# Attention and experts in one block, with semaphore waits in place of the border and of GpSimd's last drain

### What is the reference?

```python
x = x + attention(layernorm(x), ctx, ctx, W_q, W_k, W_v, b_v, W_o, b_o)   # 16 heads of 16, j < i kept
# experts, on xt = layernorm(x) as 2048 rows
scores = softmax(xt @ wg)
topv, topi = top_k(scores, 2); topv = topv / sum(topv)
pos = place of the token among those of its expert;  valid = pos < 512
disp[topi, pos] += xt * valid                   # [8, 512, 256]
h = relu(disp @ w1 + b1)                        # [8, 512, 1024]
y = h @ w2 + b2                                 # [8, 512, 256]
x = x + sum_k(topv * valid * y[topi, pos])
```

### What was edited?

Both functions now build into one block, opened once with `no_gpsimd_drain=True`. The stores into `xn_rows` are awaited by GpSimd ahead of its first gather, where SyncE awaited them at the end of the first block. A new semaphore `table_read` tells GpSimd and TensorE that the indices are made and their PSUM bank has been read. At the end GpSimd awaits the scatter-adds too, beside SyncE.

```diff
 # attention
-    block = nc.Block()
-    with block:
+    if True:
 ...
         @block.sync
 ...
             steps(step)
-            sp.wait_ge(gates_stored, 32)
-            sp.wait_ge(spare_row, 32)
-            sp.wait_ge(x2n_stored, 16 * (B + 2))
 ...
             def gather_rows():
 ...
-                dve.tensor_tensor(gather_idx[:, :], second[:, :], first_table, ALU.add)
-                then(dve.tensor_tensor(row[:, :], second[:, :], first_table, ALU.add))
+                dve.tensor_tensor(gather_idx[:, :], second[:, :], first_table, ALU.add).then_inc(table_read, 1)
+                dve.tensor_tensor(row[:, :], second[:, :], first_table, ALU.add).then_inc(table_read, 1)
+                dve.wait_ge(table_read, 2)
 # experts
-    block = nc.Block()
-    with block:
+    if True:
 ...
         @block.gpsimd
 ...
+            x2n_stored, spare_row, gates_stored = persist["rows_stored"]
+            pool.wait_ge(x2n_stored, 16 * (T // (2 * P) + 2))
+            pool.wait_ge(spare_row, 32)
+            pool.wait_ge(gates_stored, 32)
+            pool.wait_ge(persist["table_read"], 1)
             gather(0, 0)
             gather(1, 1)
             steps(step)(pool)
+            for q in range(2):
+                pool.wait_ge(scattered[q], 16 * ST * (E // 2))
 ...
         @block.tensor
 ...
+            pe.wait_ge(persist["table_read"], 2)
             turn_rows(0, 0, 0)
             steps(step)(pe)
 # program
-        for part, args in ((attention, (...)), (experts, (...))):
-            with ExitStack() as own:
-                part(nc, sem, lambda n, s, d: own.enter_context(nc.sbuf_tensor(n, s, d)), persist, *args)
+        with nc.Block(no_gpsimd_drain=True) as block:
+            for part, args in ((attention, (...)), (experts, (...))):
+                with ExitStack() as own:
+                    part(block, sem, lambda n, s, d: own.enter_context(nc.sbuf_tensor(n, s, d)), persist, *args)
```

More of the change, by code:

```diff
@@ L44, in wait_alone, with attention @@
     eng.wait_ge(semaphore, value)
-def attention(nc, sem, sb, persist, x, ctx_in, Wq, Wk, Wv, bv, Wo, bo, wg, w1, b1, w2, b2, xn_rows, out):
+def attention(block, sem, sb, persist, x, ctx_in, Wq, Wk, Wv, bv, Wo, bo, wg, w1, b1, w2, b2, xn_rows, out):
     B, S, D = x.shape
@@ L179, in attention @@
     at_done, aT_hi_ready, aT_lo_ready, op_done = sem("at_done"), sem("aT_hi_ready"), sem("aT_lo_ready"), sem("op_done")
-    x2_ready, ln2_stats, ln2_pow, x2n_ready, x2n_stored = (sem(n) for n in ("x2_ready", "ln2_stats", "ln2_pow", "x2n_ready", "x2n_stored"))
+    x2_ready, ln2_stats, ln2_pow, x2n_ready = (sem(n) for n in ("x2_ready", "ln2_stats", "ln2_pow", "x2n_ready"))
+    x2n_stored, spare_row, gates_stored = persist["rows_stored"]
+    table_read = persist["table_read"]
     x2t_done, x2T_ready, rt_done, lg_ready, top_ready, top_used = (sem(n) for n in ("x2t_done", "x2T_ready", "rt_done", "lg_ready", "top_ready", "top_used"))
@@ L189, in attention @@
     late_ratio_ready, late_gates_ready = sem("late_ratio_ready"), sem("late_gates_ready")
-    spare_row = sem("spare_row")
     chained, onehot_ready, counted, eq_ready, in_slot_ready, in_tile_ready, early_done = (
@@ L266, in attention @@
     xbT = [x2T, xn]
-    ratio_ready, gates_ready, gates_stored = (sem(f"early_{n}") for n in ("ratio_ready", "gates_ready", "gates_stored"))
+    ratio_ready, gates_ready = (sem(f"early_{n}") for n in ("ratio_ready", "gates_ready"))
     gate_tiles = xn_rows[1:, D:D + TOPK].rearrange("(t p) k -> p t k", p=P)
-    block = nc.Block()
-    with block:
+    if True:
         @block.sync
@@ L1717, in _, with experts @@
             steps(step)
-def experts(nc, sem, sb, persist, out, w1, b1, w2, b2, xn_rows):
+def experts(block, sem, sb, persist, out, w1, b1, w2, b2, xn_rows):
     E, D, C, _ = w1.shape
@@ L2102, in program @@
             "x2_stored": sem("x2_stored"),
-        }
-        for part, args in ((attention, (x, ctx_1024, Wq, Wk, Wv, bv, Wo, bo, wg, w1, b1, w2, b2, xn_rows, out)),
-                           (experts, (out, w1, b1, w2, b2, xn_rows))):
-            with ExitStack() as own:
-                part(nc, sem, lambda n, s, d: own.enter_context(nc.sbuf_tensor(n, s, d)), persist, *args)
+            "rows_stored": [sem(n) for n in ("x2n_stored", "spare_row", "gates_stored")],
+            "table_read": sem("table_read"),
+        }
+        with nc.Block(no_gpsimd_drain=True) as block:
+            for part, args in ((attention, (x, ctx_1024, Wq, Wk, Wv, bv, Wo, bo, wg, w1, b1, w2, b2, xn_rows, out)),
+                               (experts, (out, w1, b1, w2, b2, xn_rows))):
+                with ExitStack() as own:
+                    part(block, sem, lambda n, s, d: own.enter_context(nc.sbuf_tensor(n, s, d)), persist, *args)
 _INS = ['x', 'ctx_1024', 'L0_xattn_W_q', 'L0_xattn_W_k', 'L0_xattn_W_v', 'L0_xattn_b_v', 'L0_xattn_W_o', 'L0_xattn_b_o',
```

### What did one profiled run look like?

One profiled execution on the slowest core, in us unless ns is written; L12 is line 12 of the kernel. 1 busy time (PEld: TensorE's weight loads), 2 busy tenths in 40 slices (PEclk: granted clock), 3 DMA queues, 4 the chain that ended last, 5 costly groups with the idle time before them and its releaser, 6 DMA issues.

```text
span 410.6 us, 8263 instructions
## 1 busy us (share of the span) xinstructions
PE 364.0 (89%) x3046; PEld 313.0 (76%) x3046; DVE 293.4 (71%) x660; ACT 189.4 (46%) x264; POOL 214.1 (52%) x309
## 2 busy tenths in 40 slices
PE   3796899999999999984339999999999999999991
PEld 3675587878787877673318899999898899989891
DVE  6676977878787777868834696767777786776840
ACT  4422557474757465675116244262636244262400
POOL 8758877676768472453374037081634527050633
PEclk9989999999999999998558999999999999999997
DMA  8775625252616155226137028091745628040322
GB/s 220 221 204 166 185 64 144 91 148 89 172 36 167 43 148 177 67 91 170 51 84 277 2 64 253 12 278 39 229 89 162 160 66 244 20 55 2 39 29 36
DMA packets 38333, 49.16 MB, mean 120 GB/s; under 512 B 7155, under 2 KB 34197, under 8 KB 37269
## 3 DMA queue, kind: packets, MB, share of 16 engines
q1 hardware_dynamic: 29652, 34.93, 28.7%
q0 software_dynamic: 6144, 8.33, 10.8%
q10 hardware_dynamic: 2496, 5.38, 4.1%
HBM read 27.60 MB, written 8.41 MB: 88 GB/s over the span
## 4 chain that ended last, share of the span: by engine, by line
PE 46%; DMA 1%; POOL 1%; issue 1%; DVE 1%; POOLq 0%; ACT 0%; DVEq 0%
PE ps L2007 22%; PE ps L2019 19%; PE ps L2030 3%; PE ps L1990 2%; DMA Xg<-xn_rows,gather_idx 1%; POOL Xg L1839 1%; POOLq L1809 0%; DVE XT_lo L1977 0%; ACT XT_hi L1898 0%; DVE Yb L1960 0%; DVE Y L1962 0%; POOLq L1854 0%; DVEq L44 0%; POOLq L44 0%; POOLq L272 0%
## 5 line engine op out<-in xcount | busy, mean ns | idle before, releaser
L1854 POOL DMA_INDIRECT out_dram<-Y,scatter_idx x32 | 51.3, 1603 | 105.3 <-DVE Y L1971 89.9
L1889 ACT ACTIVATE hr<-ps,b_sb 128x512 f32<-128x512 f32 x64 | 43.2, 686 | 99.0 <-PE ps L2007 63.1
L902 DVE TENSOR_REDUCE nm<-ps 128x2 f32<-128x512 f32 (+1 forms) x96 | 62.6, 682 | 16.3 <-PE ps L1282 15.7
L2019 PE MATMUL ps<-w_hi,h_hi 128*128 128x256 f32 x224 | 63.2, 282 | 0.0
L2019 PE MATMUL ps<-w_lo,h_hi 128*128 128x256 f32 x224 | 62.6, 279 | 0.0
L2019 PE MATMUL ps<-w_hi,h_lo 128*128 128x256 f32 x224 | 62.5, 279 | 0.0
L1946 DVE CAST h_hi<-hr 128x512 fp32r<-128x512 f32 x60 | 27.2, 454 | 39.4 <-ACT hr L1889 39.3
L2007 PE MATMUL ps<-XT_hi,w_hi 128*128 128x512 f32 x128 | 51.2, 400 | 1.1 <-DVE XT_lo L1977 1.1
L2007 PE MATMUL ps<-XT_hi,w_lo 128*128 128x512 f32 x128 | 51.0, 398 | 0.0
L2007 PE MATMUL ps<-XT_lo,w_hi 128*128 128x512 f32 x128 | 50.9, 398 | 0.0
L2019 PEld LDWEIGHTS ps<-w_hi,h_hi 128*128 128x128 f32 x224 | 42.1, 188 | 1.6
(11 more groups left out here) (272 smaller groups left out, 902.0 us busy)
## 6 DMA issues: line engine op xcount, KB each, us to landing
raw<-in_L_ffn_w_dram SPq DMA_DIRECT2D x12, 1024.0 KB, 8.2
raw<-in_L_ffn_w_dram ACTq DMA_DIRECT2D x4, 1024.0 KB, 5.6
c_sb<-in_ctx_dram SPq DMA_DIRECT2D x8, 256.0 KB, 3.6
out_dram<-x_all SPq DMA_DIRECT2D x8, 256.0 KB, 3.1
xn_rows<-x2n SPq DMA_DIRECT2D x7, 256.0 KB, 3.3
x_all<-in_x_dram SPq DMA_DIRECT2D x1, 1280.0 KB, 6.5
w_lo<-k_h SPq DMA_DIRECT2D x9, 128.0 KB, 2.9
w_hi<-q_h SPq DMA_DIRECT2D x9, 128.0 KB, 2.5
```

The lines of the kernel that those rows point to most:

```text
L902: dve.tensor_reduce(nm[:, tile, h:h + count], max_bank[u % 2].rearrange("p (h j) -> p h j", h=count), AX_X, ALU.max, negate=True).then_inc ...
L1854: pool.indirect_dma_start(out_rows[:, :], bass.IndirectOffsetOnAxis(ap=scatter_idx[:, ST * e + j:ST * e + j + 1], axis=0), Y[q][:, j, :], ...
L1889: act.activation(hr[c % 2][:, :], h_bank[c % 4], ACT.Relu, bias=b1_sb[q][:, c:c + 1]).then_inc(hr_ready, 1)
L2019: last = pe.matmul(y_bank[j // 2][:, (j % 2) * D:(j % 2 + 1) * D], a[c % 4][:, j * P:(j + 1) * P], w[q][:, c, :], start=(c == 0 and n == 0 ...
```

### What were the times without the change?

| | before |
|---|---|
| time, median of 3 runs (lowest to highest) | 411.27 us (410.89 to 412.09) |
| the profiled execution's own time | 412.38 us |
| its span in the profile | 410.6 us |
| busy share of the span: PE, DVE, POOL, ACT | 89%, 71%, 52%, 46% |
| mean granted TensorE clock | 0.957 |

### Faster or slower?

The kernel now needs 0.68% less time.

| | before | after |
|---|---|---|
| median of 7 runs each on one chip | 412.13 us (410.89 to 412.93) | 409.85 us (407.31 to 410.79) |
| ratio of the times, 95% interval | | 0.9932 (0.991 to 0.9954) |
| the profiled execution's own time | 412.38 us | 407.31 us |
| its span | 410.6 us | 405.5 us |
| last `Y` on DVE to the end of the span | 7.91 us | 5.13 us |

The kernel became faster by 0.68%, that is 412.13 x 0.0068 = 2.8 us (1.9 to 3.7); the two medians lie 2.3 us apart. The profiled execution after is the fastest of its seven, so the 5.1 us between the two spans are not the gain: 1.4 us of them lie ahead of the last gate store, which started at 203.01 us before and at 201.60 after. So the traces are compared stage by stage.

The account below looks back on a forecast made before the run. The prediction took GpSimd's closing drain to hold the end and SyncE's wait for the last gate store to hold the border: 411.27 - 2.8 (end) - 0.3 (border) = 408.2 us, range 407.5 to 410.2.

Parts of the forecast that it names:

- only the drain held the end: Program end: from 407.6 to 410.4 us nothing but GpSimd's drain holds the end; removing it saves 2.8 us.
- 0.3 us of the border: Between the blocks: the 204.6 to 204.9 us stretch goes, the gather starts sooner, and 0.3 us pass on to the end.
- the drain is cheap at the border: Between the blocks: GpSimd's drain takes only 139 ns at 202.9 us; SyncE's wait for the last gate store releases the border.
- the drain's work might only move behind the span: Program end, rival: drain work stays inside measured time, only the border's 0.3 us gained, 411.0 us; within 0.3% given 0.12.

Follow-up runs that it names:

- border-alone kernel: Against the changed kernel: one block without a border, but GpSimd's drain back at the end and its two new scatter-add waits out; 413.68 us, ratio 1.0015 to before.

### Why was the prediction right about the time and wrong about the border?

The main cause of the measured gain is the end of the program: GpSimd's drain, 7.07 us long, outlasted everything else there. With it gone the time from the last `Y` on DVE to the end of the span fell from 7.91 to 5.13 us in one trace of the changed kernel and to 5.22 in another, 2.7 to 2.8 us, and the whole change is worth 2.8 us (0.9932, interval 0.991 to 0.9954; in a second session 0.9924).

- That only the drain held the end, for 2.8 us: right. With nothing but the second block's drain exchanged for waits, and the border left in, the kernel took 410.59 us against 412.88, ratio 0.9947 (0.9916 to 0.9978). Its time from the last `Y` to the end of the span was 5.38 us, 2.5 less, and the execution's time was 1.5 us longer than its span instead of 1.8, so that about 2.7 us are gone in all. The way to read it was not the chain of waits, which ended in the last scatter-add and the drain, but the closing instructions of each engine side by side: SyncE's drain, behind its wait for all scatter-adds, over at 407.6 us, GpSimd's at 410.4.
- That 0.3 us of the border, where all engines met between the two blocks, go and pass on to the end: wrong in the second half. The first gather did start 0.25 us sooner after the last gate store (2.53 to 2.57 us against 2.78), but in four of five traces without the border it then took 2.26 to 2.29 us instead of 1.98, and in these the first expert matmul stood 12.20 to 12.26 us behind the store against 12.15. With the border alone taken out and the drain left in, the kernel took 413.68 us against 412.88, ratio 1.0015 (0.9985 to 1.0045): no gain is seen, though this interval alone would still admit 0.3 us. The step that failed is that the start of the gather was moved forward with its length kept. Why the gather became longer stays open. The 1.23 us gather of the first trace after the change looked like a larger gain at the border, 1.1 us, and did not come back in any other trace.
- That the drain is cheap at the border, 139 ns, and costly only at the end: right as measured. It followed no indirect DMA there. But the prediction left open what the drain does, and the obvious guess, that it waits for the scatter-adds still under way, is wrong: put back behind waits for all of them, it still took 5.30 us, and the kernel 416.68 us (ratio 1.0068). In the kernel before it also ended 5.30 us after the last scatter-add's record on GpSimd. But the length isn't fixed: with two more drains earlier in the kernel the last one ended 2.98 us after that record. What sets it stays open.
- That the drain's work might only move behind the span, as the way in which nothing is gained: it didn't. The profiled execution's time was 1.8 us longer than its span both before (412.38 against 410.6) and after (407.31 against 405.5).
- The predicted 408.2 us stands beside a median of 409.85. The terms were taken off 411.27 us, the median of three runs; with four more runs the kernel before has a median of 412.13. The end's 2.8 us alone, without the border's 0.3, make 412.13 - 2.8 = 409.3 us of that, and the last 0.5 us are within the spread of the runs after (407.31 to 410.79). The low start and the border's 0.3 us both made the forecast too low, and that its range (up to 410.2 us) still held the result, by 0.35 us, is owed in part to luck.

In the kernel before, the last scatter-add's record on GpSimd is over at 405.11 us, and SyncE, which waits for its data, drains at 407.6; so the drain of 410.4 us has to be compared with that wait, not with the last record on the engine. The Trainium skill (Perfetto Trace Analysis, "DMA Instruction — SWDGE (GPSIMD)") states that the profiler's end of such an instruction is when its descriptors have been made, and not when the data has moved; the trace agrees, with 2.5 us between the two.

### What carries over to other kernels?

At the end of a program put the closing drains of all engines beside the last wait for data: if GpSimd's drain ends well after that wait, taking the drain out, with a wait for its DMAs on GpSimd in its place, is worth the difference and no more (here 2.8 us of a drain of 7.07 us). Whether GpSimd's wait is needed beside SyncE's was not tried. Don't put a wait ahead of a drain that is kept: the drain that ran beside the landing then runs behind it (here 2.5 us more at the end). And when a border falls away, follow the first instruction behind it to its end, not only to its start.

### What did the runs show of the hardware?

- GpSimd's drain ended 5.0 to 5.3 us after its last other work in five of six places behind indirect DMAs, in one of them behind waits for all their data (5.30 us), and 2.98 us after it in the sixth. It took 0.13 to 0.14 us at the border, where no indirect DMA had run, and 47 ns right behind another drain. What decides between 2.98 and 5.3 us stays open.
- The first indirect gather takes longer than the others (0.95 us), and in four of the five traces in which it started 0.25 us sooner it was 0.3 us longer: it ended 4.74 and 4.76 us after the start of the last gate store with the border, and 4.83 to 4.84 without it in these four. In the fifth it ended at 3.76. Why stays open.
- How long the attention part takes differs between executions by more than the change is worth (the last gate store starts between 201.60 and 206.69 us in the seven traces), and in these traces the granted TensorE clock goes with it. The clock rows of the pages (a digit for each 40th of the span, tenths of full speed) of the change, its second trace, before and the border-alone kernel:

```profile
...
PEclk9999999999999999998658999999999999999999
...
```

```profile
...
PEclk9999999999999999998558999999999999999999
...
```

```profile
...
PEclk9989999999999999998558999999999999999997
...
```

```profile
...
PEclk9986999999999999999657999999999999999996
...
```

In the first two the clock is granted at the upper level (2.4 GHz) for nine tenths or more of every slice up to the last two before the border, and the last gate store starts at 201.60 and 202.16 us. Before, part of the third slice was granted at the lower level (1.2 GHz) and the store starts at 203.01; in the border-alone kernel parts of the third and fourth, and it starts at 204.38. TensorE's busy share in the first three slices was the same to a tenth in all four (3, 7 and 8 or 9 tenths), so what makes the clock fall in one execution and not in the next can't be told from these rows. A difference between single traces in that part says nothing of this change.
